# Windowed attention and a mixture of experts: another way through the router and the last batch, score banks and engines of the fill, and a new order of steps

## The diff under test

- The gates of the last batch are transposed twice side by side (`twice`, gates in columns 0 to 15 and 32 to 47); ScalarE writes the transposed rows rounded to fp32r (`parts`), VectorE replaces rows 32 to 47 by what the rounding left, and each spread is one fp32r matmul of 48 rows. GpSimd copies the matrix of ones once, as fp32r.
- The router finds the gates by two broadcast operations over both choices of all four tiles instead of eight small ones.
- For the last batch the norm is done in two halves: VectorE takes statistics, GpSimd the power, VectorE scales the rows, and each half is stored by itself.
- Of the first batch VectorE moves k and v (ScalarE before); a small Exp at the start of ScalarE comes before its first wait. The transposed x is the first load, TensorE waits for it and the weights alone.
- For the first batch the odd score tiles use the banks of the gate and up products, so tiles alternate between two pairs of banks.
- The lists of steps are new on all engines.

```diff
@@ -28,47 +28,49 @@
 TURN = dict(
-    PE=[("scores", 0), ("gate_w", 0), ("down", 5), ("up", 0), ("logits_t",), ("scores", 1), ("down", 6),
-        ("gate_w", 1), ("down", 7), ("down", 8), ("gates_t",), ("gate_w", 2), ("up", 1), ("scores", 2),
-        ("gate_w", 3), ("up", 2), ("pv", 0), ("scores", 3), ("gate_w", 4), ("up", 3), ("qk",), ("gate_w", 5),
-        ("pv", 1), ("down", 0), ("down", 1), ("pv", 2), ("up", 4), ("gate_w", 6), ("pv", 3), ("up", 5),
-        ("heads_t",), ("up", 6), ("proj",), ("gate_w", 7), ("down", 2), ("down", 3), ("v",), ("gate_w", 8),
-        ("up", 7), ("down", 4), ("up", 8), ("x1_t",)],
-    ACT=[("scores", 0), ("logits",), ("logits_t",), ("silu", 0), ("scores", 1), ("silu", 1), ("exp", 0),
-        ("gates_t",), ("silu", 2), ("scores", 2), ("silu", 3), ("exp", 1), ("exp", 2), ("scores", 3), ("silu", 4),
-        ("q", 1), ("exp", 3), ("silu", 5), ("q", 2), ("q", 3), ("q", 0), ("k",), ("silu", 6), ("heads_t",),
-        ("silu", 7), ("keep",), ("store",), ("v", 0), ("v", 1), ("x1",), ("silu", 8), ("v", 2), ("x1_t",), ("v", 3)],
-    DVE=[("scores", 0), ("router", 0), ("router", 1), ("router", 2), ("up", 0), ("scores", 1), ("up", 1),
-        ("exp", 0), ("scores", 2), ("up", 2), ("residual",), ("exp", 1), ("scores", 3), ("exp", 2), ("up", 3),
-        ("pv", 0), ("exp", 3), ("up", 4), ("pv", 1), ("up", 5), ("norm",), ("proj",), ("up", 6), ("up", 7),
-        ("x1_t",), ("up", 8)],
-    POOL=[("scores", 0), ("scores", 1), ("exp", 0), ("scores", 2), ("exp", 1), ("gate", 1), ("scores", 3),
-        ("exp", 2), ("exp", 3), ("gate", 2), ("gate", 3), ("gate", 4), ("norm",), ("proj",), ("gate", 5),
+    PE=[("scores", 0), ("gate_w", 0), ("down", 5), ("logits_t",), ("up", 0), ("scores", 1), ("down", 6),
+        ("gate_w", 1), ("down", 7), ("scores", 2), ("gates_t",), ("down", 8), ("gate_w", 2), ("qk",), ("up", 1),
+        ("scores", 3), ("gate_w", 3), ("pv", 0), ("up", 2), ("pv", 1), ("up", 3), ("gate_w", 4), ("down", 0),
+        ("up", 4), ("pv", 2), ("down", 1), ("gate_w", 5), ("pv", 3), ("up", 5), ("gate_w", 6), ("heads_t",),
+        ("down", 2), ("proj",), ("gate_w", 7), ("up", 6), ("v",), ("down", 3), ("gate_w", 8), ("up", 7),
+        ("down", 4), ("up", 8), ("x1_t",)],
+    ACT=[("scores", 0), ("logits",), ("logits_t",), ("silu", 0), ("scores", 1), ("exp", 0), ("silu", 1),
+        ("gates_t",), ("scores", 2), ("silu", 2), ("exp", 1), ("k",), ("scores", 3), ("q", 0), ("exp", 2),
+        ("silu", 3), ("exp", 3), ("keep",), ("silu", 4), ("q", 3), ("q", 2), ("silu", 5), ("q", 1), ("heads_t",),
+        ("silu", 6), ("silu", 7), ("store",), ("v", 0), ("v", 1), ("silu", 8), ("x1",), ("v", 2), ("x1_t",),
+        ("v", 3)],
+    DVE=[("scores", 0), ("router", 0), ("router", 1), ("scores", 1), ("router", 2), ("exp", 0), ("residual",),
+        ("up", 0), ("scores", 2), ("up", 1), ("exp", 1), ("scores", 3), ("up", 2), ("exp", 2), ("up", 3),
+        ("pv", 0), ("exp", 3), ("up", 4), ("pv", 1), ("norm",), ("up", 5), ("proj",), ("up", 6), ("up", 7),
+        ("up", 8), ("x1_t",)],
+    POOL=[("scores", 0), ("exp", 0), ("scores", 1), ("scores", 2), ("exp", 1), ("scores", 3), ("exp", 2),
+        ("gate", 1), ("exp", 3), ("gate", 2), ("gate", 3), ("gate", 4), ("norm",), ("gate", 5), ("proj",),
         ("gate", 6), ("gate", 7), ("gate", 8), ("xb",)],
...
 FILL = dict(
-    PE=[("scores", 0), ("scores", 1), ("qk",), ("scores", 2), ("scores", 3), ("pv", 0), ("pv", 1), ("pv", 2),
+    PE=[("scores", 0), ("scores", 1), ("scores", 2), ("scores", 3), ("pv", 0), ("pv", 1), ("qk",), ("pv", 2),
         ("pv", 3), ("heads_t",), ("proj",), ("v",), ("x1_t",)],
-    ACT=[("scores", 0), ("weights", 0), ("scores", 1), ("exp", 0), ("scores", 2), ("exp", 1), ("scores", 3),
-        ("exp", 2), ("q", 0), ("q", 1), ("exp", 3), ("k",), ("q", 2), ("weights", 1), ("q", 3), ("heads_t",),
-        ("v", 0), ("x1",), ("v", 1), ("v", 2), ("x1_t",), ("v", 3)],
-    DVE=[("scores", 0), ("scores", 1), ("exp", 0), ("scores", 2), ("exp", 1), ("scores", 3), ("pv", 0), ("exp", 2),
-        ("exp", 3), ("pv", 1), ("proj",), ("weights", 0), ("weights", 1), ("x1_t",)],
+    ACT=[("scores", 0), ("scores", 1), ("exp", 0), ("scores", 2), ("exp", 1), ("scores", 3), ("exp", 2),
+        ("exp", 3), ("weights", 0), ("q", 0), ("q", 3), ("k",), ("q", 2), ("q", 1), ("weights", 1), ("heads_t",),
+        ("v", 0), ("v", 1), ("v", 2), ("x1",), ("x1_t",), ("v", 3)],
+    DVE=[("scores", 0), ("k",), ("scores", 1), ("exp", 0), ("v", 0), ("scores", 2), ("exp", 1), ("scores", 3),
+        ("exp", 2), ("exp", 3), ("pv", 0), ("weights", 0), ("pv", 1), ("proj",), ("weights", 1), ("v", 1),
+        ("v", 2), ("v", 3), ("x1_t",)],
     POOL=[("scores", 0), ("scores", 1), ("exp", 0), ("scores", 2), ("exp", 1), ("scores", 3), ("exp", 2),
...
 DRAIN = dict(
-    PE=[("gate_w", 0), ("down", 5), ("logits_t",), ("gate_w", 1), ("down", 6), ("down", 7), ("down", 8), ("up", 0),
-        ("gate_w", 2), ("gate_w", 3), ("gates_t",), ("up", 1), ("spread", 1), ("spread", 2), ("up", 2),
-        ("gate_w", 4), ("down", 0), ("spread", 3), ("gate_w", 5), ("up", 3), ("down", 1), ("spread", 4), ("up", 4),
-        ("gate_w", 6), ("spread", 5), ("up", 5), ("down", 2), ("gate_w", 7), ("up", 6), ("spread", 6),
-        ("gate_w", 8), ("up", 7), ("down", 3), ("down", 4), ("up", 8), ("spread", 7), ("spread", 8)],
-    ACT=[("silu", 0), ("logits",), ("logits_t",), ("silu", 1), ("silu", 2), ("gates_t",), ("spread", 1),
-        ("silu", 3), ("silu", 4), ("silu", 5), ("silu", 6), ("spread", 3), ("spread", 5), ("silu", 7),
-        ("spread", 7), ("silu", 8), ("keep",), ("store",)],
-    DVE=[("router", 0), ("router", 1), ("router", 2), ("up", 0), ("residual",), ("up", 1), ("up", 2), ("norm",),
-        ("gate", 2), ("up", 3), ("up", 4), ("gate", 4), ("up", 5), ("up", 6), ("gate", 6), ("up", 7), ("up", 8),
-        ("gate", 8)],
+    PE=[("gate_w", 0), ("down", 5), ("logits_t",), ("down", 6), ("up", 0), ("down", 7), ("gate_w", 1), ("down", 8),
+        ("gate_w", 2), ("gates_t",), ("gate_w", 3), ("up", 1), ("gate_w", 4), ("up", 2), ("spread", 1),
+        ("down", 0), ("up", 3), ("gate_w", 5), ("spread", 2), ("spread", 3), ("up", 4), ("down", 1), ("spread", 4),
+        ("up", 5), ("gate_w", 6), ("spread", 5), ("up", 6), ("spread", 6), ("gate_w", 7), ("down", 2),
+        ("spread", 7), ("down", 3), ("up", 7), ("down", 4), ("spread", 8), ("up", 8), ("gate_w", 8)],
+    ACT=[("logits",), ("logits_t",), ("silu", 0), ("silu", 1), ("silu", 2), ("gates_t",), ("silu", 3),
+        ("spread", 1), ("silu", 4), ("silu", 5), ("spread", 3), ("silu", 6), ("silu", 7), ("spread", 5),
+        ("store",), ("spread", 7), ("keep",), ("silu", 8)],
+    DVE=[("router", 0), ("router", 1), ("router", 2), ("up", 0), ("residual",), ("up", 1), ("gates_t",), ("up", 2),
+        ("up", 3), ("up", 4), ("up", 5), ("gate", 2), ("norm",), ("up", 6), ("gate", 4), ("up", 7), ("gate", 6),
+        ("up", 8), ("gate", 8)],
     POOL=[("gate", 1), ("gate", 3), ("norm",), ("gate", 5), ("gate", 7)],
...
@@ -104,9 +106,11 @@
         head_rows = sb("head_rows", [128, HG])
+        tiny = sb("tiny", [128, 2])
         q_scale, q_bias = sb("q_scale", [128, HG]), sb("q_bias", [128, HG])
         places = sb("places", [128, E])
-        expert_rows = sb("expert_rows", [E, E // 2, 128])
+        rows_raw = sb("rows_raw", [W + E, E // 2, 128])
+        expert_rows = sb("expert_rows", [W + E, E // 2, 128], F32R)
         masked = sb("masked", [128, G, W])
...
@@ -148,11 +152,15 @@
         lt = sb("lt", [128, N])
-        rt = sb("rt", [128, 5, T, E])
+        rt = sb("rt", [128, 3, T, E])
+        picked = sb("picked", [128, T, 2, E])
         rs = sb("rs", [128, 2, T])
...
         gt = sb("gt", [E, N])
+
+        twice = sb("twice", [128, T, W + E])
+        parts = sb("parts", [W + E, N], F32R)
         gate_rows = sb("gate_rows", [128, E // 2, N])
...
@@ -175,13 +183,15 @@
         m0, m1 = pb("m0", [128, N]), pb("m1", [128, N])
-        pg, pu = pb("pg", [128, N]), pb("pu", [128, N])
+        gate_up = pb("gate_up", [128, 2, N])
+        pg, pu = gate_up[:, 0, :], gate_up[:, 1, :]
+        sc_alt = gate_up[:, :, :].rearrange("p a (s g w) -> p (a s) g w", g=G, w=2 * W)
         pd = pb("pd", [128, T, C])
...
-        qkv_in = sem("qkv_in")
+        w_in, qkv_in = sem("w_in"), sem("qkv_in")
         att_in, ffn_in = sem("att_in"), sem("ffn_in")
-        const_dve = sem("const_dve")
+        const_dve, const_first = sem("const_dve"), sem("const_first")
         const_pool = sem("const_pool")
...
@@ -226,18 +237,23 @@
         ob_done = sem("ob_done")
+        var_done = sem("var_done")
         out_dma = sem("out_dma")
...
         ATT_IN, FFN_IN = 16 * 6, 16 * 7
-        QKV_IN, K_IN = 16 * 3, 16 * G
-        ROUTE = 9
+        QKV_IN, K_IN = 16 * 2, 16 * G
+        ROUTE = 10
         block = ctx.enter_context(nc.Block())
...
             eng.nop(nofuse=True)
+
+        def scores_psum(b, t):
+
```

(153 more changed lines are left out.)

3 lines of the change are left out of this document (2 added, 1 removed).

## The program it belongs to

```python
def _layernorm(x, axis=-1, eps=1e-05):
    m = jnp.mean(x, axis=axis, keepdims=True)
    v = jnp.var(x, axis=axis, keepdims=True)
    return (x - m) / jnp.sqrt(v + eps)
...
def attn(x, qkv_w, qkv_b, proj_w, proj_b):     # x: [8, 512, 128], 16 heads of 8, window 32
    qkv = x @ qkv_w.T + qkv_b
    qkv = qkv.reshape(B, N, 3, H, D).transpose(2, 0, 3, 1, 4)
    q, k, v = (qkv[0], qkv[1], qkv[2])
    attn = jnp.einsum('bhnd,bhmd->bhnm', q, k) * SCALE
    pos = jnp.arange(N)
    rel = pos[None, :] - pos[:, None]
    attn = attn + (slopes[:, None, None] * rel.astype(jnp.float32))[None]
    attn = jnp.where(jnp.abs(rel) >= 32, -jnp.inf, attn)
    attn = jnp.where(rel > 0, -jnp.inf, attn)
    attn = jax.nn.softmax(attn, axis=-1)
    out = jnp.einsum('bhnm,bhmd->bhnd', attn, v)
    return out.transpose(0, 2, 1, 3).reshape(B, N, C) @ proj_w.T + proj_b

def ffn(x, gate_w, gate_b, shared_wg, shared_wu, shared_wd, experts_wg, experts_wu, experts_wd):
    # 16 experts of width 64, the two best of each row, and a shared one
    router_logits = jax.nn.sigmoid(x @ gate_w + gate_b)
    expert_values, expert_indices = jax.lax.top_k(router_logits, k=2)
    expert_values = expert_values / jnp.sum(expert_values, axis=-1, keepdims=True)
    hg = jnp.einsum('bsd,edi->bsei', x, experts_wg)
    hu = jnp.einsum('bsd,edi->bsei', x, experts_wu)
    all_outputs = jnp.einsum('bsei,eid->bsed', jax.nn.silu(hg) * hu, experts_wd)
    selected = jnp.take_along_axis(all_outputs, expert_indices[..., None], axis=2)
    expert_weighted = jnp.sum(expert_values[..., None] * selected, axis=2)
    return x + mlp(x, shared_wg, shared_wu, shared_wd) + expert_weighted

x = _layernorm(x + attn(x, ...))
x = _layernorm(x + ffn(x, ...))
```

## The kernel as it stood

| | |
|---|---|
| measured | 387.02 us median |
| profiled execution | 385.38 us, span 383.4 us |
| busy, share of the span | PE 85%, PEld 66%, ScalarE 68%, VectorE 62%, GpSimd 54% |
| DMA | 27.99 MB, mean 73 GB/s |

### One profiled run, no edit

How to read it: one execution, slowest core, us unless ns; L and a number is a source line. 1 busy time by engine, 2 the same in 40 slices (tenths; PEclk the granted TensorE clock), 3 DMA queues, 4 the chain that set the end, 5 groups by cost and what they waited for, 6 DMA issues and landing times.

```text
span 383.4 us, 11755 instructions
## 1 busy us (share of the span) xinstructions
PE 326.1 (85%) x4512; PEld 254.3 (66%) x4512; DVE 237.5 (62%) x616; ACT 259.1 (68%) x387; POOL 208.4 (54%) x208
## 2 busy tenths in 40 slices
PE   3485567989999998999899999999999987979991
PEld 1454455767766877787777786777678865865670
DVE  0156528844787388756986589649864894636232
ACT  2826168867887787968886978788878883462231
POOL 5147313756269735875378727872687369441221
PEclk9987569999999999999999999999999998999997
DMA  6701010910175114721191029201731064000001
GB/s 162 265 27 30 13 44 23 213 47 3 56 164 103 46 55 103 147 55 55 53 197 27 27 58 215 58 27 57 170 69 35 2 149 78 19 10 0 0 2 55
DMA packets 21977, 27.99 MB, mean 73 GB/s; under 512 B 2304, under 2 KB 11200, under 8 KB 21952
## 3 DMA queue, kind: packets, MB, share of 16 engines
q1 hardware_dynamic: 21952, 27.63, 30.4%
HBM read 23.47 MB, written 2.33 MB: 67 GB/s over the span
## 4 chain that ended last, share of the span: by engine, by line
PE 61%; DVE 12%; ACT 9%; issue 8%; POOL 4%; DMA 3%; SPq 1%; ACTq 0%; DVEq 0%; POOLq 0%
PE pd L763 11%; PE sc L820 10%; PE pu L713 5%; PE pg L713 4%; PE bank L840 3%; PE pg L715 3%; PE pg L714 3%; PE pu L714 3%; PE pu L715 3%; DVE rt L608 3%; ACT x L538 2%; PE m L803 2%; PE m L863 2%; PE bank L844 2%; PE m L791 2%
## 5 line engine op out<-in xcount | busy, mean ns | idle before, releaser
L423 POOL TENSOR_TENSOR hid<-hid,gate_rows 128x512 f32<-128x512 f32 x60 | 76.4, 1292 | 48.3 <-ACT gate_rows L453 24.8
L632 DVE TENSOR_TENSOR hid<-ga,pu 128x512 f32<-128x512 f32 (+1 forms) x72 | 49.0, 680 | 45.8 <-PE pu L715 40.8
L406 POOL TENSOR_TENSOR sf<-sf,mx 128x512 f32<-128x512 f32 x32 | 36.3, 1133 | 71.0 <-DVE mx L652 70.0
L464 ACT ACTIVATE ga<-pg 128x512 f32<-128x512 f32 (+1 forms) x72 | 43.1, 598 | 38.8 <-PE pg L715 37.7
L763 PEld LDWEIGHTS pd<-wd,hid 128*128 128x128 f32 x512 | 63.5, 191 | 5.7 <-issue 1.7
L820 PE MATMUL sc<-k_groups,q_heads 128*128 128x256 f32 (+1 forms) x256 | 63.6, 394 | 3.8 <-DVE sf L648 3.6
L763 PE MATMUL pd<-wd,hid 128*128 128x128 f32 x512 | 65.2, 276 | 0.0
L413 POOL TENSOR_TENSOR p_prev<-pt,alibi_prev 128x512 f32<-128x512 f32 x32 | 53.0, 1658 | 11.6 <-DVE pt L658 11.6
L820 PEld LDWEIGHTS sc<-k_groups,q_heads 128*128 128x128 f32 x256 | 47.6, 199 | 11.8 <-issue 5.0
L713 PE MATMUL pg<-xh,wg_hi 128*128 128x512 f32 (+1 forms) x72 | 36.6, 508 | 6.1 <-DVE xl L685 3.2
L464 ACT ACT_TABLE_LOAD x29 | 37.2, 1283 | 0.5
(11 more groups left out here) (88 smaller groups left out, 581.3 us busy)
## 6 DMA issues: line engine op xcount, KB each, us to landing
gate_rows<-gates_scratch SPq DMA_DIRECT2D x28, 512.0 KB, 7.9
xtin<-in_xt SPq DMA_DIRECT2D x8, 256.0 KB, 4.5
xtv<-in_xt SPq DMA_DIRECT2D x8, 256.0 KB, 2.7
xin<-in_x SPq DMA_DIRECT2D x8, 256.0 KB, 3.1
out<-ob SPq DMA_DIRECT2D x8, 256.0 KB, 2.3
k_groups<-k SPq DMA_DIRECT2D x28, 64.0 KB, 2.0
hid<-in_w_gate SPq DMA_DIRECT2D x1, 552.0 KB, 5.8
hid<-in_w_up SPq DMA_DIRECT2D x1, 544.0 KB, 6.0
```

The costliest lines, as they stand in the source:

```text
L406: pool.tensor_tensor(flat, flat, mx[:, t % 2, :].rearrange("p (a w) -> p a w", w=1) .broadcast_to([128, G * SBT, W]), ALU.subtract).then_i ...
L423: pool.tensor_tensor(hid[:, j, :], hid[:, j, :], gate_rows[:, j - 1, :], ALU.mult).then_inc(gated, 1)
L464: act.activation(ga[0:rows, j % 3, :], pg[0:rows, :], ACT.Silu).then_inc(silu_out, 1)
L632: dve.tensor_tensor(hid[0:rows, j, :], ga[0:rows, j % 3, :], pu[0:rows, :], ALU.mult).then_inc(hid_done, 1)
```

## Forecast, written ahead of the run

TensorE was taken to bound the middle, with sure gains at the ends. Terms 2.4 + 1 + 4.8 + 1.5 + 2 + 4 = 15.7 us took 387.0 to 371.3 us; forecast 371 us, range 365 to 378 us.

## On the chip

Faster: a run takes 5.6% less time than it did.

The kernel after takes 365.93 us (median of 4, 364.8 to 368.05), the kernel before 387.5 us beside it. The ratio is 0.9436, with a 95% interval of 0.9369 to 0.9504. (Two of the five executions of the experiment with fp32 spreads, the profiled one among them, took 1.5% and 2.2% longer than its median at a lower clock, so only its times are used.)

The account below looks back on a forecast made before the run.

Parts of the forecast that it names:

- Last experts: Last batch's experts: eight two-pass fp32 spreads made fp32r save 0.7 us each, 5.6 us; less waits, 4.8 us counted.
- Last norm in halves: Kernel's end, 8.5 us chain: first power starts before second half's statistics; shift and part of scaling leave; 1.5 us.
- First scores 2 us sooner: Fill: table load ahead of the wait, k moved beside q on VectorE, earlier loads; first scores start 2 us sooner.
- Two pairs of banks and the rest of the fill: 37.7 us after first scores, clock 0.71: tiles wait for one pair; with two, VectorE limits at some 3 us a tile; 4 us.
- A shorter router and the new order: Middle turns: at most TensorE's 2.3 us idle; 0.4 us for each of six turns, 1 us ahead of the last.
- the equal treatment of the turns: Middle turns: the same gain, 0.4 us, counted for each of six turns; 1 us for the turn ahead of the last.
- The strongest way to a slower kernel: New order: one moved step costs TensorE 3 us in each of seven turns, 21 us; time 392.5 us; slower's chance 0.04.

## Review

### Why the prediction was right, and which of its terms were off

The main cause. The kernel went from 387.5 to 365.93 us, and no single part has most of it. Four parts make up nearly all of it: the router by broadcasts (alone it took the kernel before from 387.16 to 380.24 us), the second pair of score banks in the fill (without it the kernel after takes 371.85 us, 5.9 us more), the fp32r spreads of the last batch (without them 370.97 us, 5.0 us more), and the last norm in halves (2.0 us in the trace: 8.52 us from the last sum to the end before, 6.52 us after). The first scores also start 1.4 us sooner. 6.9 + 5.9 + 5.0 + 2.0 + 1.4 is 21.2 us of the 21.6 us. That it comes so near is partly luck: the first three are differences of medians that are uncertain by 1.5 to 4 us each, and the last two are read from the two traces and were not undone by themselves. The new order of steps in the middle turns has no net part in it: with the old order back and all else new the kernel took 365.56 us.

The prediction said 371 us, with 365 to 378 us as its range, so the time is inside it, 5 us below the forecast and 0.9 us from the edge. Its five terms are 15.7 us, and the same five stretches gave 20.0 us in the traces. Turns are the seven middle ones, each from the rounding of one batch's x1 to that of the next; the first and the last of them stand outside the loop. Term by term:

- *Last experts: eight fp32 spreads of 1.12 us against 0.40 us, less some waits, 4.8 us.* Right: the stretch went from 37.85 to 33.31 us (4.5 us), and undoing this part alone cost 5.0 us. The 0.40 us at most for an fp32r product is the length of records; an fp32r spread has 0.49 us. From its start to the next start a spread now takes 0.32 to 0.34 us in place of 1.05 us, so the 0.7 us a spread that was counted is there. The Trainium skill, on the page "FP8 and Floating Point Precision" in its section "TensorE Precision Notes", says that true fp32 takes four passes through the array. The trace has two records for an fp32 product of 512 columns where an fp32r product has one, and three times the time from start to start; that agrees in direction, but how many passes lie in a record no run here shows.
- *Last norm in halves: 1.5 us.* Right in kind, 0.5 us short: 2.0 us. One thing that was not counted is that the power over 2 instead of 4 columns takes 0.70 us instead of 1.04 us on GpSimd.
- *First scores 2 us sooner.* 1.4 us. ScalarE's moves of q begin 2.0 us sooner, but the move of k took VectorE 3.03 us where ScalarE took 2.74 us, so it is no faster there, only beside q, and it ends 1.4 us sooner. Which of the early loads, the early table load and the move to VectorE gave how much was not taken apart.
- *Two pairs of banks and the rest of the fill: 4 us.* This is the term that was mis-sized most: the stretch went from 38.0 to 30.5 us, 7.5 us. The wait for the fold was seen, but not what it does to TensorE's clock. With one pair of banks and all else new, the stretch has a granted clock of 0.68 and 22.55 us of matmuls; with two pairs it is 0.88 and 18.95 us. Both lie between the two levels, 1.2 GHz (0.5) and 2.4 GHz (1.0); what the engine did before was to wait for a fold ahead of each tile, 5.4 us in all with one pair and 0.3 us with two. The prediction read 0.71 in the profile and took it as a fixed price.
- *A shorter router and the new order: 0.4 us for each of six turns and 1 us for the turn ahead of the last, 3.4 us.* The sum is near (the seven turns together are 4.6 us shorter), but by luck, as the parts are not. The later loop turns gained 2.1 us each, close to all of the 2.3 us in which TensorE had been idle. But the turn ahead of the last, which was to gain 1 us, lost 0.5 us, and the loop's first turn lost 2.7 us. The router by broadcasts, put into the kernel before alone, gave the seven turns 5.7 us (from 284.6 to 278.9 us in the traces); the new order, put there alone, cost them 3.1 us. The step that failed is the equal treatment of the turns.
- *The strongest way to a slower kernel: a moved step makes TensorE wait 3 us more in each of seven turns.* It was there in size, but in two turns only, and TensorE waited for no other engine. With the new order TensorE stands still for 3.1 us in the loop's first turn and for 3.5 us in the turn ahead of the last, in the middle of a row of small matmuls, with nothing to wait for by the profile.

What makes those stalls. With each load of gate rows cut to a quarter (512 to 128 KB), they are gone: the two turns take 38.6 and 36.6 us in place of 44.0 and 41.8 us, and the kernel 353.73 us. The stalls come only in the turns whose code runs for the first time: the loop's later turns give out the same loads as closely and have none. So both the loads and the first run of the code are needed. In the first two turns the new order gives the gate rows, the next x and k to the DMA queues within 4 us; in the turn ahead of the last there is no x or k to load, and the loads of gate rows alone go with the longest stall. In each of the three turns one 16 KB packet of the queue that the profile calls `instruction` starts within about 1 us of the start of the stall, and none of these packets falls into the loop's later turns. That TensorE's own code stood behind those loads fits all of this; that it was its code, and no other thing behind the same loads, was not isolated. On this the Trainium skill, on the page "Runtime: NRT & Kernel Launch" in its section "Instruction fetch mechanics", says that each sequencer fetches its code through a DMA queue of its own and that the price of that is mostly hidden. If the stalls are that fetch, it did not stay hidden here. What was measured is 8.4 us of stalls in three turns, and a lower clock with them in the two turns of the long ones (0.96, where the cut loads left 1.00; 40.03 us of matmuls in the loop's first turn against 38.11 us with the cut loads).

### What to carry to other kernels

A new order of steps also moves what runs while loads are under way, and an engine that waits for none of these loads can stop behind them where its code runs for the first time; so compare first turns and later turns of a loop apart, and look at "issue" idles in the first ones. A chain of small operations that the busiest engine waits for is worth shortening, though its own engine is idle much of the time: eight operations of 1.68 us together made into two of 0.29 us gave 5.4 to 6.9 us over eight batches. Where a stretch shows a low granted clock, a wait taken out of it can also give back a part of the matmuls' own time: here 3.6 us of the 7.1 us by which the stretch was shorter.

### What the runs showed that was not expected

- Cutting each of the four loads of gate rows of a batch from 512 KB to 128 KB took the kernel after from 365.93 to 353.73 us, though the DMA engines are busy for only a third of the span (33.2% of 16 engines). Of the 12.2 us, 8.4 us are the stalls and 3.6 us shorter matmuls in the two turns with the long ones. As an estimate of the room left, it is an upper bound: that kernel leaves work out.
- The new order alone made the kernel slower by 0.6% while it shortened four of seven turns by 1 us each.
- The router's gain is 6.9 us by the medians of the timed runs, and 5.4 us between the two profiled spans (383.4 and 378.0 us); its size is known no better than that.
